# Causal attention multiplied at the heads' own 32 partitions, in groups of four heads, with split projections

### Which function is being tuned?

```python
def _L1_xattn_ref(q, latent_kv, Wq, Wkv_expand, Wout):      # q: layernorm(x), 4 x 512 x 512
    NH = 16; HD = 32                                        # latent_kv: 4 x 1024 x 128
    qp = q @ Wq.T
    k, v = jnp.split(latent_kv @ Wkv_expand.T, 2, axis=-1)
    qh, kh, vh = (split into 16 heads of 32)
    scores = jnp.einsum('bhqd,bhkd->bhqk', qh, kh) / sqrt(32)
    scores = jnp.where(causal, scores, finfo.min)           # tril of 512 x 1024
    out = jnp.einsum('bhqk,bhkd->bhqd', softmax(scores), vh)
    return out @ Wout.T

x = x + _L0_xattn_ref(...); x = x + _L0_ffn_ref(...)
x = x + _L1_xattn_ref(_layernorm(x), ctx_512, ...)
x = x + _L1_ffn_ref(...)
```

### What was edited?

The projections of queries, keys and values become three fp32r products of split operands in place of one f32 product. The stacking goes: the scores of a head are four products that accumulate, each on the head's own 32 partitions (one on a single row for the maximum), and the products of two heads alternate. A group of four heads is now the unit: the maxima of a whole group are taken by VectorE with the mask as second operand, in steps 3 to 6 of the eight steps of the group before, and one set of four matmuls turns them into rows. The weighing has two products of 32 columns for each head, one with the values and one with ones, into two buffers; ScalarE copies their sums out, and one reciprocal serves a group. GpSimd no longer stages weights and values. Removed lines are left out of the diff, as they stand in the listing above.

```diff
--- before.py
+++ after.py
@@ -1273,65 +1273,46 @@
...
 def causal_attention(nc, t, g):
...
+    PAIRS = GH // 2
...
+    MAXIMA_AT = {3: ((0, 0), (0, 1)), 4: ((0, 2), (0, 3)), 5: ((1, 0), (1, 1)), 6: ((1, 2), (1, 3))}
...
+        wq_h, wq_l = (s.sb(f"wq_{part}", [P, KD, D], F32R) for part in "hl")
...
+        ctxT_h, ctxT_l = (s.sb(f"ctxT_{part}", [P, S], F32R) for part in "hl")
...
+        hqT_h, hqT_l = (s.sb(f"hqT_{part}", [P, KD, S], F32R) for part in "hl")
...
+        qh, ql, kh, kl = ([s.sb(f"{n}{j}", [P, S], F32R) for j in range(2)] for n in ("qh", "ql", "kh", "kl"))
+        masks, seen = s.sb("masks", [P, S]), s.sb("seen", [P, 1])
+        negf, neg = s.sb("negf", [P, P]), s.sb("neg", [P, P], F32R)
+        identr, minus, onesr = (s.sb(n, [P, P], F32R) for n in ("identr", "minus", "onesr"))
...
+        top = s.sb("top", [P, TB, P], F32R)
+        nmax = [s.sb(f"nmax{j}", [P, S], F32R) for j in range(2)]
+        probs = [[s.sb(f"probs{pp}{ab}", [P, TB, S]) for ab in range(2)] for pp in range(2)]
...
+        ps_v, ps_n = s.ps("ps_v"), s.ps("ps_n")
...
+        def rows(j):
+            return slice(j * HD, (j + 1) * HD)
...
         def _(sp):
@@ -1339,178 +1320,162 @@
...
+                sp.wait_ge(ctx_low, b + 1)
...
         def _(pool):
...
+            pool.memset(masks[:], 0.0).then_inc(consts, 1)
...
+            pool.affine_select(out=masks[:, S - P:S], in_=masks[:, S - P:S], compare_op=ALU.is_ge, fill=NEG, base=0,
...
+            pool.affine_select(out=negf[:], in_=negf[:], compare_op=ALU.is_ge, fill=NEG, base=0,
...
         def _(pe):
...
+            def three(out, w_parts, x_parts, start, stop):
+                (wh, wl), (xh, xl) = w_parts, x_parts
+                pe.matmul(out, wh, xh, start=start, stop=False)
+                pe.matmul(out, wh, xl, start=False, stop=False)
+                return pe.matmul(out, wl, xh, start=False, stop=stop)
...
+            def project_q(b, gr):
...
+                pe.wait_ge(nm_put, G + 1)
+                cols = slice(gr * P, (gr + 1) * P)
...
+                    mm = three(pa[:], (wq_h[:, k, cols], wq_l[:, k, cols]), (hqT_h[:, k, :], hqT_l[:, k, :]), k == 0, k == KD - 1)
...
+            def project_k(b, gr):
...
+                pe.wait_ge(low, G * 2 + 2)
+                cols = slice(gr * P, (gr + 1) * P)
+                three(pb[:], (wk_h[:, cols], wk_l[:, cols]), (ctxT_h[:], ctxT_l[:]), True, True).then_inc(proj, 1)
...
+            def for_max(b, gr, pair, st):
...
+                pe.wait_ge(high, G * 2 + 2)
...
+                for ab in range(2):
+                    hs = rows(pair * 2 + ab)
+                    pe.wait_ge(maxed, G * 16 + pair * 8 + st * 2 + ab + 1)
+                    pe.matmul(ps_max[ab][:, 0:w], qh[i][hs, st * P:w], kh[i][hs, 0:w], start=True, stop=True).then_inc(smax, 1)
...
+            def max_rows(b, gr):
...
+                pe.wait_ge(maxed, G * 16 + 18)
+                pe.wait_ge(low, G * 2 + 4)
...
+                    mm = pe.matmul(pa[:, st * P:(st + 1) * P], top[:, st, :], minus[:], start=True, stop=True)
...
+            def scores(b, gr, pair, l):
...
+                at = G * 16 + pair * 8 + l * 2
+                if pair == 0 and l == 0:
+                    pe.wait_ge(nm_put, G + 2)
+                    pe.wait_ge(low, G * 2 + 4)
+                heads = [(ps_s[ab][:, 0:S - l * P], rows(pair * 2 + ab)) for ab in range(2)]
+                ls, ss = slice(l * P, (l + 1) * P), slice(l * P, S)
+                for ab, (out, hs) in enumerate(heads):
+                    pe.wait_ge(p_made, at + ab + 1)
+                    pe.matmul(out, kh[i][hs, ls], qh[i][hs, ss], start=True, stop=False)
+                for out, hs in heads:
+                    pe.matmul(out, kh[i][hs, ls], ql[i][hs, ss], start=False, stop=False)
+                for out, hs in heads:
+                    pe.matmul(out, kl[i][hs, ls], qh[i][hs, ss], start=False, stop=False)
+                for out, hs in heads:
+                    pe.matmul(out, onesr[hs.start:hs.start + 1, :], nmax[i][hs.start:hs.start + 1, ss], start=False, stop=False)
+                for ab in range(2):
+                    pe.matmul(ps_s[ab][:, 0:P], identr[:], neg[:], start=False, stop=True).then_inc(s_made, 1)
...
+            def weigh(b, gr, pair, l):
...
+                    pe.wait_ge(ov_put, G * 2 + pair + 1)
+                pe.wait_ge(p_made, G * 16 + pair * 8 + l * 2 + 4)
+                ss = slice(l * P, S)
+                for ab in range(2):
...
+                    p = probs[pair][ab][:, l, ss]
+                    pe.matmul(ps_v[rows(j), ss], v[:, l, h * HD:(h + 1) * HD], p, start=l == 0, stop=l == TB - 1)
+                for ab in range(2):
...
+                    p = probs[pair][ab][:, l, ss]
+                    mm = pe.matmul(ps_n[rows(j), ss], t.ones[:, 0:HD], p, start=l == 0, stop=l == TB - 1)
...
+            def prepare(b, gr):
+                project_q(b, gr)
+                project_k(b, gr)
+                for pair in range(PAIRS):
+                    for st in range(TB):
+                        for_max(b, gr, pair, st)
+                max_rows(b, gr)
...
+            def group(b, gr):
+                for pair in range(PAIRS):
+                    for l in range(TB):
+                        step = pair * TB + l
+                        scores(b, gr, pair, l)
+                        if gr + 1 < NG:
+                            if step == 0:
+                                project_q(b, gr + 1)
+                            if step == 1:
+                                project_k(b, gr + 1)
+                            for p, st in MAXIMA_AT.get(step, ()):
+                                for_max(b, gr + 1, p, st)
+                        if pair:
+                            weigh(b, gr, 0, l)
+                        elif gr:
+                            weigh(b, gr - 1, 1, l)
+                        if gr + 1 < NG and step == 7:
+                            max_rows(b, gr + 1)
...
             with pe.Fori(0, B) as b:
...
+                    ts = slice(tt * P, (tt + 1) * P)
+                    three(ps_max[tt % 2][:], (ctxT_h[:, ts], ctxT_l[:, ts]), (wv_h[:], wv_l[:]), True, True).then_inc(v_made, 1)
...
+                prepare(b, 0)
+                for gr in range(NG):
+                    group(b, gr)
+                for l in range(TB):
+                    weigh(b, NG - 1, 1, l)
+                pe.wait_ge(o_put, b * NG + NG + 2)
...
@@ -1518,118 +1483,127 @@
...
         def _(act):
...
+            def high_q(b, gr):
...
+                act.wait_ge(proj, G * 2 + 1)
+                act.activation(qh[i][:], pa[:], ACT.Copy, scale=SC).then_inc(high, 1)
...
+            def high_k(b, gr):
...
+                act.wait_ge(proj, G * 2 + 2)
+                act.copy(kh[i][:], pb[:]).then_inc(high, 1)
...
+            def put_max(b, gr):
...
+                act.wait_ge(nm_row, G + 1)
+                act.copy(nmax[i][:], pa[:]).then_inc(nm_put, 1)
...
+            def exps(b, gr, pair, l):
...
+                if l == 0:
+                    act.wait_ge(weighed, G * 2 + pair + 1)
+                for ab in range(2):
+                    act.wait_ge(s_made, G * 16 + pair * 8 + l * 2 + ab + 1)
+                    act.activation(probs[pair][ab][:, l, l * P:S], ps_s[ab][:, 0:S - l * P], ACT.Exp).then_inc(p_made, 1)
...
+            def put_pair(b, gr, pair):
...
+                act.wait_ge(weighed, G * 2 + pair + 3)
+                act.wait_ge(o_put, G + 1)
+                act.copy(wsum[i][hs, :], ps_v[hs, :])
+                act.copy(psum[i][hs, :], ps_n[hs, :]).then_inc(ov_put, 1)
...
+            def group(b, gr):
+                for pair in range(PAIRS):
+                    for l in range(TB):
+                        step = pair * TB + l
+                        exps(b, gr, pair, l)
+                        if gr + 1 < NG:
+                            if step == 0:
+                                high_q(b, gr + 1)
+                            if step == 1:
+                                high_k(b, gr + 1)
+                    if pair:
+                        put_pair(b, gr, 0)
+                    elif gr:
+                        put_pair(b, gr - 1, 1)
+                if gr + 1 < NG:
+                    put_max(b, gr + 1)
...
+            for k in range(KD):
+                act.copy(wq_h[:, k, :], wq[:, k, :]).then_inc(w_high, 1)
+            act.copy(wk_h[:], wk[:]).then_inc(w_high, 1)
+            act.copy(wv_h[:], wv[:]).then_inc(w_high, 1)
             with act.Fori(0, B) as b:
...
+                act.copy(ctxT_h[:], ctxT[:]).then_inc(ctx_high, 1)
...
+                    act.copy(hqT_h[:, k, :], ps_s[k % 2][:]).then_inc(hq_high, 1)
...
+                high_q(b, 0)
+                high_k(b, 0)
+                put_max(b, 0)
+                for gr in range(NG):
+                    group(b, gr)
+                put_pair(b, NG - 1, 1)
...
         def _(dve):
...
+            def low_q(b, gr):
...
```

(291 more changed lines are left out.)

40 lines of the change are left out of this document (20 added, 20 removed).

### Where does the old version spend its time?

How to read it: one execution, slowest core, us unless ns; L and a number is a source line. 1 busy time by engine, 2 the same in 40 slices (tenths; PEclk the granted TensorE clock), 3 DMA queues, 4 the chain that set the end, 5 groups by cost and what they waited for, 6 DMA issues and landing times. The chain is left out here.

```text
span 3966.7 us, 45847 instructions
## 1 busy us (share of the span) xinstructions
PE 3201.4 (81%) x13650; PEld 2273.2 (57%) x13650; DVE 2176.7 (55%) x3345; ACT 1493.7 (38%) x2699; POOL 1175.9 (30%) x1361
## 2 busy tenths in 40 slices
PE   7999889998998899982899298988956688888850
PEld 5665456654665466642788265655644577777740
DVE  3777367746776477731444454644655455555544
ACT  2555255534555256510432043333422233333310
POOL 1555145532554155503210400000006421212116
PEclk8999999999999999985899698998957899999985
DMA  5000000000000000010432400000014354544436
GB/s 212 0 0 4 11 1 0 0 11 5 0 0 11 0 0 0 0 43 17 153 129 75 127 1 3 3 0 3 0 47 143 123 178 156 180 154 179 155 130 191
DMA packets 94375, 242.40 MB, mean 61 GB/s; under 512 B 13477, under 2 KB 19573, under 8 KB 87413
## 3 DMA queue, kind: packets, MB, share of 16 engines
q1 hardware_dynamic: 68852, 168.31, 11.8%
q0 software_dynamic: 25472, 73.47, 5.9%
HBM read 180.79 MB, written 60.95 MB: 61 GB/s over the span
## 5 line engine op out<-in xcount | busy, mean ns | idle before, releaser
L614 DVE TENSOR_TENSOR la_probs_l<-la_ring,la_probs_h 128x512 fp32r<-128x512 f32 x512 | 550.8, 1079 | 225.7 <-ACT la_probs_h L545 225.7
L323 POOL TENSOR_TENSOR la_summed<-la_summed,la_ring 128x512 f32<-128x512 f32 x384 | 517.4, 1347 | 422.2 <-ACT la_ring L543 413.9
L543 ACT ACTIVATE la_ring<-la_ps_s 128x512 f32<-128x512 f32 x512 | 306.7, 599 | 205.5 <-PE la_ps_s L391 196.8
L586 DVE TENSOR_REDUCE la_pmax<-la_ps_max 128x1 f32<-128x512 f32 x512 | 343.7, 682 | 40.6 <-PE la_ps_max L371 31.5
L545 ACT CAST la_probs_h<-la_ring 128x512 fp32r<-128x512 f32 x512 | 317.2, 619 | 16.3
L371 PE MATMUL la_ps_max<-la_k,la_q 128*128 128x512 f32 x512 | 215.9, 445 | 69.8 <-DVE la_q L575 47.6
L390 PE MATMUL la_ps_s<-la_q,la_k 128*128 128x512 f32 x512 | 266.7, 521 | 5.4 <-ACT la_q L520 2.7
L1063 PE MATMUL ex_ps_tr<-all_ident,ex_xg 128*128 128x128 f32 x736 | 114.3, 295 | 164.4 <-DVE ex_xT_l L1171 106.4
L349 PE MATMUL la_misc<-la_hqT,la_was 128*128 128x512 f32 x512 | 233.1, 598 | 3.8 <-ACT la_kvT L567 3.8
L1122 ACT CAST ex_wgu_h<-ex_wgu 128x512 fp32r<-128x512 f32 (+1 forms) x176 | 101.2, 647 | 356.6 <-PE ex_ps_y L1055 250.2
L319 POOL TENSOR_TENSOR la_summed<-la_ring 128x512 f32<-128x512 f32 x64 | 81.7, 1277 | 509.6 <-ACT la_ring L543 509.6
(11 more groups left out here) (256 smaller groups left out, 7436.7 us busy)
## 6 DMA issues: line engine op xcount, KB each, us to landing
y<-ex_y SPq DMA_DIRECT2D x184, 256.0 KB, 2.0
ex_wgu<-in_wgu SPq DMA_DIRECT2D x36, 1024.0 KB, 5.3
ex_wd<-in_wd SPq DMA_DIRECT2D x44, 512.0 KB, 7.6
ex_wgu<-in_wgu SPq DMA_DIRECT2D x8, 1408.0 KB, 6.5
xn<-rt_xn SPq DMA_DIRECT2D x32, 256.0 KB, 3.3
fold_wo<-in_wo SPq DMA_DIRECT2D x4, 1024.0 KB, 13.3
fold_wq<-in_wq SPq DMA_DIRECT2D x4, 1024.0 KB, 14.8
all_x<-in_x SPq DMA_DIRECT2D x1, 4096.0 KB, 24.1
```

What stands on the lines that cost most here:

```text
L323: pool.tensor_tensor(psum_p[j], psum_p[j], probs[l % PR], ALU.add).then_inc(p_seq, 1)
L543: act.activation(probs[l % PR], ps_s[l % 2][:], ACT.Exp).then_inc(p_made, 1)
L586: dve.tensor_reduce(pmax[:, n // 2, n % 2:n % 2 + 1], ps_max[n % 2][:], AX.X, ALU.max).then_inc(part_max, 1)
L614: dve.tensor_tensor(probs_l[l % PR][:], probs[l % PR], probs_h[l % PR][:].bitcast(F32), ALU.subtract).then_inc(p_low, 1)
```

### How long did it take before?

| | |
|---|---|
| time, median of 3 (lowest to highest) | 3972.96 us (3972.39 to 3977.55) |
| span of the profiled execution | 3966.7 us |
| busy TensorE, its weight loads | 3201.4 us (81%), 2273.2 us (57%) |
| busy VectorE, ScalarE, GpSimd | 2176.7 us (55%), 1493.7 us (38%), 1175.9 us (30%) |

### What was expected?

TensorE was taken to set the stage's pace. Pairing's 80 us gain was cancelled by waits and handovers; first-group preparation (8 us) and splitting and copying (3) gave +11 us per batch, +44 in all, less some overlap: 4010 us, between 3905 and 4110.

### Faster or slower?

Run time went up by 5.0%.

| | before | after |
|---|---|---|
| time, median | 3972.68 us | 4169.87 us |
| span of the profiled execution | 3966.7 us | 4169.8 us |
| busy TensorE | 3201.4 us | 3353.5 us |
| busy VectorE | 2176.7 us | 2106.4 us |
| busy ScalarE | 1493.7 us | 1460.7 us |

The changed kernel takes 1.0500 times as long (95% interval 1.0476 to 1.0524), 197 us more. Nearly all of it lies in the stage: from its first normalization to its last addition it takes 822 us (2278.0 to 3099.7 us), where it took 628 (2271.6 to 2899.4 us). That is 194 of the 203 us between the two profiled spans.

What follows compares the result with a forecast made beforehand.

Steps and rivals of the forecast that it cites:

- TensorE sets the pace of the stage: In the stage repeated every 156.9 us per batch of four, TensorE's matmuls follow each other with little idle time.
- Two heads at different partitions run side by side: Score and weighing products: paired heads make a group about 20 us, singly about 35; taken as likeliest, shown by no row.
- Each term at the full clock's price: TensorE products in the stage: 512 columns priced at about 0.87 us in f32 and 0.24 us in fp32r.
- Products of a group about 20 us: TensorE in a group of four heads: about 20 us with heads side by side, against 25 before.
- waits for maxima 7 us: TensorE waits about 1.8 us for VectorE's maxima at each second one, 7 us per group that prepares a successor.
- the handover of the maximum rows 2 us: A whole group's maximum rows pass through ScalarE before the next group's scores, 2 us more.
- a gain of 5 us per group is cancelled: Side-by-side products gain 5 us per group, 80 in all; waits for maxima and the maximum rows' handover cancel it.
- Everything scales with columns: Pricing of TensorE products in the stage: cost proportional to columns, a head streaming 1280 causal columns per product.
- About 8 us for preparing a batch's first group: Each batch's first group: sixteen maxima instead of four with nothing beside them, about 8 us more.
- 3 for splitting and copying: Per batch: splitting the inputs and copying sums before the 3.36 us reciprocal add some 3 us.
- The top of the range is heads that don't run side by side: The range's upper end, 4110 us, stands for two heads' products failing to run side by side on TensorE.

### Why was the prediction right on the direction and wrong on the size?

The kernel was forecast slower, at 4010 us, between 3905 and 4110; it took 4169.87 us, 197 us more than before.

**The main cause is TensorE's granted clock.** In the loop over the groups it fell from 0.97 to 0.69, and a group of four heads, about 28 us before, mostly took 41. The same kernel with TensorE's pauses filled by products of the whole array, and the second maxima of a step issued behind its weighing, had a clock of 0.93 in the loop and took 4026 us: 144 of the 197 us went with work added and none taken away. About 22 of these are waits for VectorE that the order took away (58.8 us of them in the stage of the changed kernel, 36.3 with the order alone); the rest, near 120 us, goes with the clock. The order alone, with nothing added, brought 116 us. Pauses by themselves are not the cause: filled with pairs of products on 32 partitions they vanished, TensorE was busy for 98% of a group, and the clock there was 0.66; the time went down by only 17 us. Whole products in the same pauses gave that group a clock of 0.95, and 83 us less. What the changed kernel did before the one fall that was read step by step was a row of score and maximum products on 32 partitions, with a pause of 0.54 us for VectorE and only short weighings, of 256 and 128 columns, between.

The Trainium skill (TensorE: Matmul & The Clock Gate, What's actually happening) has the clock set by how busy the engine has been recently. The busy share in the profile does not tell the cases here apart: 98% went with 0.66, 97% with 0.95.

**Point by point.**

- *TensorE sets the pace of the stage*: right for the loop, where TensorE was busy for 90% of the time. VectorE's and ScalarE's busy times went down and the stage became longer.
- *Two heads at different partitions run side by side*: right. At the full clock a pair of products of 256 columns starts 0.12 us after the pair before it, the time of one.
- *Each term at the full clock's price*: wrong, and this is the step that failed. Rows of before at a clock of 1.00 were carried over to a stretch that the change itself slowed. By the runs that term is worth near 120 of the 197 us; the forecast had none for it.
- *Products of a group about 20 us, waits for maxima 7 us, the handover of the maximum rows 2 us, so that a gain of 5 us per group is cancelled*: the sum of 29 us was near by luck. With its waits filled or hidden and a clock of 1.00 a group took 28.3 us, 0.4 more than four heads before. Of that 1.8 us lie between the maximum rows and the next group's scores (1.3 us with the order alone, without the added products there), and 0.6 us are two waits for VectorE, which leaves about 26 us for the products, not 20. The waits for maxima in the changed kernel were 2.7 us per group, not 7: one error hid the other. Nor do the terms cancel as they stand: 9 us in 12 groups against 5 us in 16 is a loss of 28 us, which the forecast set to nothing.
- *Everything scales with columns*: wrong for short products, and the largest part of the six missing us. The four score products of two heads took 1.13 us in a step of 512 columns and still 0.59 us in one of 128, a quarter of the columns, and the masks behind them 0.27 and 0.37 us. With masks the four steps of a pair of heads took 4.6 us, about 9 us for the group, where the sum had 4.8 for the scores and named no masks. The times are distances between starts in the group at clock 1.00:

```profile
2509.96 0.49 PE L1394 MATMUL ca_ps_s<-ca_qh,ca_kh 32*128 32x512 f32 x2
...
2511.09 0.44 PE L1402 MATMUL ca_ps_s<-ca_neg,ca_identr 128*128 128x128 f32 x2
2511.36 0.44 PE L1344 MATMUL ca_pa<-ca_hqT_h,ca_wq_h 128*128 128x512 f32 x1
...
2521.61 0.33 PE L1394 MATMUL ca_ps_s<-ca_qh,ca_kh 32*128 32x128 f32 x2
...
2522.20 0.44 PE L1402 MATMUL ca_ps_s<-ca_neg,ca_identr 128*128 128x128 f32 x2
2522.57 0.33 PE L1369 MATMUL ca_ps_max<-ca_kh,ca_qh 32*128 32x128 f32 x2
```

- *About 8 us for preparing a batch's first group, 3 for splitting and copying*: near in size; the two were not measured apart. With the clock mended and the waits hidden the preparation took 8.4 us longer than before and the loop 2.8, and the kernel stood 48 us above the one before; with the 22 us of waits it would be about 70 (an estimate), where the forecast was 44.
- *The top of the range is heads that don't run side by side*: wrong. They did, and the time still came out 60 us above the top. The risk that counted was not in the range.

**What stays open.** No run took the narrow products away at unchanged pauses, so how a wide product and a narrow one weigh against each other isn't known. The 8.4 us of the preparation are put down to its maxima, since VectorE was busy there for 18.1 us in place of 9.4, and were not tested by a run of their own.

### What carries over to other kernels?

Packing heads side by side can pay only while the clock stays, and short products gain less than their columns promise: here a group at the full clock took 28.3 us, against 27.9 unpacked. Put wide products between the narrow ones and look at the granted clock of each stretch after such a change, since the same kernel moved by 116 us when one pair of products was issued later. A price read at the full clock holds for the new code only where that clock is still granted. A producer and a consumer on two engines with two buffers want other work between the two requests, and a whole group's preparation with nothing beside it (8.4 us per batch here) is paid in full.

### What did the runs show of the hardware?

The granted clock stayed at 0.66 while TensorE was busy for 98% of a 42.67 us stretch, much of it on 32 of 128 partitions. Filler products that compute nothing of use made the kernel 83 us faster. An addition with a maximum and a written accumulator on VectorE took two instructions, 0.71 us for 512 columns and 0.14 us for the accumulator, in the second group of the changed kernel:

```profile
L1579 DVE CUSTOM_DVE_ANT_0 ca_ps_max<-ca_ps_max,ca_masks 128x512 f32<-128x512 f32 x4 | 2.7, 712 | 0.0
L1579 DVE DVE_READ_ACCUMULATOR2_ANT ca_top<- 128x1 fp32r x16 | 2.3, 141 | 0.0
```
